# Pair-interleaved one-hots over eight PSUM banks in a graph kernel's edge-counting stage, and one gate matmul per expert in its third network

### Which function is being tuned?

```python
h = jnp.einsum('nd,od->no', x, W) + b            # third round
out = jax.ops.segment_sum(h[col], row, num_segments=3125)
...
m = jax.ops.segment_sum(xt[src], dst, ...) * Binv[:, None]    # fourth round, twice
out = jax.ops.segment_sum(m[dst], src, ...) * Dinv[:, None]
```

```python
for e in range(8):
    y = jax.nn.gelu(tokens @ w1[e] + b1[e], approximate=False) @ w2[e] + b2[e]
    out = out + combine[:, e:e + 1] * y
```

### What was edited?

Keys and local sources are held in bf16. The one-hots of eight steps are made by two VectorE instructions instead of sixteen; two steps lie interleaved, so that TensorE reads every second element of a pair. The ramp `iob` is stored twice over for that. The PSUM blocks take eight banks instead of four. ScalarE loads its group ends into registers by eight instead of by ten. In `feed_forward`, `share` is 2 for the third network (16 chunks, 8 experts) and 1 for the first (16 chunks, 32 experts); the fourth has no gates. With 2, one gate matmul serves two chunks, and VectorE reads its result twice.

```diff
-BANKS = 4
+BANKS = 8
@@ count_cells
-    iob = sb("ciob", [P, P], BF16)
-    dhot, shot = sb("dhot", [P, RING, P], BF16), sb("shot", [P, RING, P], BF16)
+    PAIRS = LOT // 2
+    iob = sb("ciob", [P, P, 2], BF16)
+    dhot, shot = sb("dhot", [P, RING // 2, P, 2], BF16), sb("shot", [P, RING // 2, P, 2], BF16)
...
-        dve.tensor_copy(iob[:], k.iota)
+        dve.tensor_copy(iob[:], k.iota.unsqueeze(2).broadcast_to([P, P, 2]))
         dve.drain().then_inc(blank, 1)
+        def lot_of(values, lot):
+            return (values[:, lot * LOT:(lot + 1) * LOT].rearrange("p (a b) -> p a b", b=2).unsqueeze(2)
+                    .broadcast_to([P, PAIRS, P, 2]))
+        count = iob[:].unsqueeze(1).broadcast_to([P, PAIRS, P, 2])
         for lot in range(LOTS):
             wait(dve, done, LOT * lot + LOT - RING)
-            for n in range(lot * LOT, (lot + 1) * LOT):
-                dve.tensor_scalar(dhot[:, n % RING, :], iob[:], keys[:, n:n + 1], None, ALU.is_equal)
-                mm = dve.tensor_scalar(shot[:, n % RING, :], iob[:], locals_[:, n:n + 1], None, ALU.is_equal)
-            mm.then_inc(hot, 1)
+            a = lot * PAIRS % (RING // 2)
+            dve.tensor_tensor(dhot[:, a:a + PAIRS, :, :], count, lot_of(keys, lot), ALU.is_equal)
+            dve.tensor_tensor(shot[:, a:a + PAIRS, :, :], count, lot_of(locals_, lot), ALU.is_equal).then_inc(hot, 1)
...
-                pe.matmul(pc[:, ds(at[j], 1), :], dhot[:, n % RING, :], shot[:, n % RING, :], start=False, stop=True,
+                r = n % RING // 2
+                pe.matmul(pc[:, ds(at[j], 1), :], dhot[:, r, :, n % 2], shot[:, r, :, n % 2], start=False, stop=True,
...
-            if g % 10 == 0:
-                m = min(10, GROUPS - g)
+            if g % LOT == 0:
+                m = min(LOT, GROUPS - g)
                 ends = awaited(k, mybir.EngineType.Activation, T.ends[0:1, 4 * g + 3:4 * (g + m - 1) + 4:4], 0, STEPL)
-            act.wait_ge(done, ends[g % 10])
+            act.wait_ge(done, ends[g % LOT])
@@ feed_forward
-    pm = [ps(f"pm{i}", [P, G, P]) for i in range(2)] if sel is not None else None
+    share = max(1, F.chunks // F.experts)
+    pm = [ps(f"pm{i}", [P, G // share, P]) for i in range(2)] if sel is not None else None
...
-                for j in range(G):
-                    n = g * G + j
+                for j in range(G // share):
+                    n = g * G + j * share
                     mm = pe.matmul(pm[g % 2][:, j, :], sel[:, n * P:(n + 1) * P],
...
-                dve.tensor_tensor(hm[g % 2][:], h[g % 2][:], pm[g % 2][:], ALU.mult).then_inc(gated, 1)
+                dve.tensor_tensor(hm[g % 2][:].rearrange("p (e s) q -> p e s q", s=share),
+                                  h[g % 2][:].rearrange("p (e s) q -> p e s q", s=share),
+                                  pm[g % 2][:].unsqueeze(2).broadcast_to([P, G // share, share, P]),
+                                  ALU.mult).then_inc(gated, 1)
@@ build
-            keys, locals_ = psb("keys", [P, STEPL]), psb("locals", [P, STEPL])
+            keys, locals_ = psb("keys", [P, STEPL], BF16), psb("locals", [P, STEPL], BF16)
```

### What did one profiled run look like?

The page is one execution under the profiler, slowest core; times in us unless marked ns, Lnnn a source line. Parts: engine busy times, 40 slices in busy tenths (PEclk is TensorE's granted clock), DMA queues, the critical chain, the costliest instruction groups (busy, mean ns, idle before and its releaser), DMA issues. The chain is left out here.

```text
span 5123.5 us, 78113 instructions
## 1 busy us (share of the span) xinstructions
PE 3671.1 (72%) x22692; PEld 2856.0 (56%) x22694; DVE 2353.6 (46%) x7599; ACT 1351.5 (26%) x3470; POOL 1728.9 (34%) x1822
## 2 busy tenths in 40 slices
PE   5420067774399988544566668889899878987988
PEld 2310045552288864333455556659788766866877
DVE  6930066665521120899455541244322354544672
ACT  0000255550122223355333323224322210000122
POOL 4777677770777730000677720000000000001010
PEclk6555577776589999555788868869899988988999
DMA  2000144441100013111555520028200023323400
GB/s 98 22 3 3 43 107 107 107 106 15 38 4 3 3 59 151 42 62 61 138 148 149 148 42 13 2 78 223 69 0 0 2 97 114 129 98 105 129 37 25
DMA packets 307184, 356.40 MB, mean 70 GB/s; under 512 B 224240, under 2 KB 255302, under 8 KB 305408
## 3 DMA queue, kind: packets, MB, share of 16 engines
q1 hardware_dynamic: 237312, 233.68, 14.7%
q0 software_dynamic: 69632, 119.86, 9.4%
HBM read 273.77 MB, written 100.96 MB: 73 GB/s over the span
## 5 line engine op out<-in xcount | busy, mean ns | idle before, releaser
L1030 POOL DMA_INDIRECT rows<-table,meta_src x440 | 416.1, 946 | 731.3 <-PEq L1101 597.6
L416 POOL DMA_INDIRECT slots_src<-meta_dst,row_src x440 | 432.3, 983 | 257.6 <-issue 133.8
L2205 PEld LDWEIGHTS ph<-yT,w 128*128 128x128 f32 x4048 | 487.9, 193 | 41.5 <-issue 32.3
L2205 PE MATMUL ph<-yT,w 128*128 (+1 forms) x4048 | 503.3, 278 | 7.7 <-ACTq L2236 4.4
L2252 ACT ACTIVATE h<-ph,b 128x128 f32<-128x128 f32 x1000 | 284.7, 367 | 705.3 <-PE pm L2210 611.7
L1030 POOL DMA_INDIRECT rows<-table,meta_dst x440 | 416.3, 946 | 147.3 <-issue 114.4
L416 POOL DMA_INDIRECT slots_dst<-pay,row_dst x416 | 400.6, 963 | 187.1 <-issue 126.5
L2283 DVE TENSOR_TENSOR hm<-h,pm 128x512 f32<-128x512 f32 x200 | 137.5, 687 | 632.8 <-ACT h L2252 632.8
L1578 PE MATMUL po<-parts,block 128*128 128x256 f16 (+1 forms) x3750 | 418.3, 273 | 0.1
L2225 PE MATMUL po<-w,hm 128*128 128x256 f32 x1600 | 398.8, 392 | 1.0 <-DVE hm L2283 1.0
L1095 PE MATMUL pacc<-rows,oh 128*128 128x256 f32 x880 | 295.6, 487 | 134.4 <-ACT oh L1123 83.7
(11 more groups left out here) (438 smaller groups left out, 5848.7 us busy)
## 6 DMA issues: line engine op xcount, KB each, us to landing
block<-cells_src SPq DMA_DIRECT2D x75, 800.0 KB, 4.5
block<-cells_dst SPq DMA_DIRECT2D x50, 800.0 KB, 4.3
table<-row SPq DMA_DIRECT2D x25, 896.0 KB, 3.6
segments<-stage SPq DMA_DIRECT2D x163, 128.0 KB, 1.7
cells_src<-segments SPq DMA_DIRECT2D x652, 32.0 KB
cells_dst<-turned SPq DMA_DIRECT2D x25, 800.0 KB, 5.4
w<-in_f_w SPq DMA_DIRECT2D x4, 2048.0 KB
rows<-table,meta_dst POOLq DMA_INDIRECT x440, 2.8
```

The costliest lines, as they stand in the source:

```text
L416: pool.indirect_dma_start(out=S.slots, out_offset=bass.IndirectOffsetOnAxis(ap=S.row[:, c:c + 1], axis=0), in_=pay[:, c, :], in_offset=Non ...
L1030: pool.indirect_dma_start(out=rows[:, slot, :], out_offset=None, in_=table, in_offset=bass.IndirectOffsetOnAxis(ap=idx[:, n, field:field + ...
L2205: mm = pe.matmul(ph[g % 2][:, j, :], w1[:, c, n * P:(n + 1) * P], k.yT[:, c, ds(t * P, P)], start=(c == 0), stop=(c == KC - 1))
```

### How fast was the old version?

| | |
|---|---|
| time, median of 3 (lowest to highest) | 5123.59 us (5122.8 to 5125.03) |
| the profiled execution: time, span in the trace | 5125.29 us, 5123.5 us |
| counting stage, 2080 to 2442 us of the span | 362 us |
| there busy: VectorE, ScalarE, TensorE | 348.88, 195.34, 161.88 us |
| there granted TensorE clock | 0.50 |
| third network, 3640 to 4070 us | 430 us |
| there busy: TensorE, ScalarE, VectorE | 427.83, 115.12, 92.32 us |
| there granted TensorE clock | 1.00 |

### Faster or slower?

Change in run time: -1.1%.

The kernel takes 5068.05 us (5067.57 to 5070.17) against 5123.34 us before (both medians of four): 55.3 us less, ratio 0.9892 with a 95% interval of 0.9875 to 0.9909. The two profiled spans, 5065.8 and 5123.5 us, differ by 57.7 us.

A forecast was written before the change was run, and what follows sets the result against it. After VectorE, ScalarE's 309 us chain was to bound the counting stage (317 us instead of 362), with TensorE busy throughout in the third network: 5123.6 - 45 - 16 = about 5062 us, range 5040 to 5086.

The forecast's parts named there:

- VectorE sets the pace before: Counting stage of the kernel before: VectorE works 349 of 362 us, practically never idle before a one-hot, 2.60 us a lot.
- ScalarE's chain comes next: Counting stage: 163 x 1.43 + 16.3 x 4.65 = 309 us, plus some 8 us of start and end; 45 us saved.
- TensorE's chain of 289 us: Counting stage: 134 lots at 1.78 us plus 17 loads of eight indices at 2.95 us, 289 us, below ScalarE's 309.
- Eight banks let the two chains run out of step: Counting stage: with eight PSUM banks the longest of TensorE's and ScalarE's chains counts, rather than their sum.
- If VectorE stayed at the rate of the f32 comparison: Counting stage: two 1024-column instructions at 1.19 us, 2.37 us a lot, 318 us in all; about 28 us would be saved.
- Two-byte operands might be quicker: VectorE's one-hots in the counting stage: the 318 us are an upper bound, since all operands are now bf16.
- The step that was mis-sized: Third network: four gate matmuls take 0.32 us; two fewer in each of 100 groups save 16 us.
- The feared path to slower: Counting stage: reading every second element could double TensorE's loads and matmuls, chain some 425 us, kernel about 5180; slower 0.05.

### Why was the prediction right, and where its sizes were off?

The prediction was 5062 us with a range of 5040 to 5086; the kernel takes 5068.05 us. The main cause of the gain is that VectorE's one-hots ceased to set the pace of the counting stage: 2144 instructions with 348.5 us of busy time became 268 with 173.0 us, and the stage went from 361.1 to 315.0 us. With the one-hots of before put back alone, and all else changed, the stage took 361.6 us.

- VectorE sets the pace before. Right. It waited 0.1 us in the whole stage, and eight banks and smaller loads gave nothing while its old instructions stayed.
- ScalarE's chain comes next, 163 groups at 1.43 us plus loads in proportion to the values loaded, 309 us and some 8 us of start and end: 317 us. Measured 315.0 us: 5 us to its first copy, and 310 us from there to the end. The gap at a load went from 4.80 us for ten values to about 3.93 us for eight. Less the ordinary 0.15 us that is 0.465 and 0.47 us a value, so by these gaps loading by eights instead of tens changed nothing, as said; no run changed the size of the load alone.
- TensorE's chain of 289 us lies below it. Nearly: first to last matmul takes 294.7 us, because lots often take 1.9 us or more where 1.78 us was counted. Setting 289 against 309 us leaves out that ScalarE must still copy and zero the last groups after the last matmul, 11.6 us in the kernel before. So the two chains end much closer together, some 5 us apart: with half of the zeroing left out, the stage got only 5.3 us shorter. That ScalarE's chain was the longer one was right by little.
- Eight banks let the two chains run out of step. Right: with four banks the stage took 327.8 us, 12.8 us more, and TensorE 17.8 us more from first to last matmul.
- If VectorE stayed at the rate of the f32 comparison, 28 us would be saved in the stage. Too little: with keys and local sources left in f32 and all else changed, VectorE waited for nobody, as assumed, but 41.4 us were saved. The bound was computed from the duration of an instruction, 1.19 us, and the end of the stage on top; the next instruction starts 0.09 us before the one ahead has ended in the records, 1.13 us apart at 1.22 us each.
- Two-byte operands might be quicker; the sum did not count on it. They are: 692 ns against 1221 ns for the same 1024 columns, 0.61 us against 1.13 us from start to start. The Trainium skill, page "VectorE: DVE Perf Modes", section "What auto-detection actually checks", says that the engine takes its mode 2×_1P if every tensor is 16-bit with a step of one; the trace agrees, with one pair of keys repeated along all 128 positions of the ramp, as the interleaved layout does it. Since ScalarE is the limit, this rate is worth only 4.7 us here.
- The step that was mis-sized is the third network: 16 us were expected from two gate matmuls fewer in each of 100 groups, and the stage gave 11.2 us. The prediction took a quarter of the 0.32 us of four matmuls for each. Two take 0.21 to 0.22 us, so one more costs 0.05 us, and about 0.1 us is the change from one kind of matmul to the other, which stays. That is 4.8 of the 6 us by which the kernel came out slower than forecast; the counting stage gave 1.1 us more than forecast, and some 2 us lie outside both stages.
- The feared path to slower, TensorE reading every second element, costs nothing that can be seen: the weight load takes 104 ns before and after, the matmul 285 and 284 ns, the quickest lots 1.78 us in both.

Not settled is a small rest: the two stages gained 57.3 us and the median 55.3 us. In the profile after, the work ahead of the counting stage ended 3.2 us earlier than in the one before, and the work outside both stages behind it took 2.8 us longer. The former was 3.5 us earlier already where the stage that writes the keys begins. What makes such differences stays open; they are large enough for the rest.

### What carries over to other kernels?

Before forecasting the gain, work out the next chain with all its register loads, and add to a producer's chain what its consumer must still do after its last result. Here the next chain lay close below: two VectorE instructions for sixteen, with keys in f32, shortened VectorE's work by 13%, from 348.5 to 304.4 us, and that gave 41.4 us; bringing it down to 173.0 us with bf16 keys gave only 4.7 us more, as ScalarE needs 310 us. A term taken from a group of four equal instructions holds its fixed part too; a smaller group keeps that part.

### What did the runs show of the hardware?

- VectorE's records overlap: 128-column comparisons last 253 ns on average but start 162 ns apart (348.5 us over 2144), and 1024-column ones last 692 or 1221 ns and start 0.61 or 1.13 us apart. A rate is better read from starts than from durations.
- Some register loads are dear in a stage of short instructions: about 0.47 us a value for ScalarE's group ends, and 2.95 us more in a lot where TensorE loads the counts of freed banks that its next eight lots wait for. In the changed counting stage ScalarE's loads come to some 73 us (155 values after its first copy, at 0.47 us), almost a quarter of it. Yet the eight block numbers that TensorE loads before every lot fit into 0.59 us. The kernel leaves the runtime bounds check out for these alone; whether the check is what costs, no run shows.
- A step of two bf16 elements in both operands left weight load and matmul as they were, 104 ns and 284 to 285 ns on average, at a granted clock of 0.5. The Trainium skill, page "SBUF — State Buffer", section "Door 1: The DMA port swizzle", puts the free stride at up to eight bf16 elements; the trace agrees for two, and no run here tried more.
